# Nine buffers instead of three in the second of two passes over an adjacency matrix, six of them in memory that the first pass's operands held

## The diff under test

In the second pass the groups go round through nine places instead of three. Six new places, each of the size of one `a_full` buffer, are the lower and the upper halves (column blocks 0 to 7, and 8 to 15) of `x_hi`, `z_hi` and `z_lo`. The first three groups of the second pass go into the lower halves, and may be loaded when the first pass has done with column block 7 in its last row block (for `z_hi` and `z_lo`, also when z is whole up to block 7); the next three go where they went before, `a_full`; then three into the upper halves, once the first pass has ended. A group's load is issued where its place becomes free, and never ahead of an earlier group's; at one place of ScalarE's program there can now be several groups.

```diff
+NALL = 9
-    landed = [64 * (n // NBUF + 1) for n in range(len(groups))]
-    loads_at = {g.first + g.units: groups[g.n + NBUF] for g in groups[:-NBUF]}
+    n_first = sum(not g.second for g in groups)
+    in_order = [3, 4, 5] + [(n_first + k) % NBUF for k in range(NBUF)] + [6, 7, 8]
+    place, before, landed, held = [], [], [], {}
+    for g in groups:
+        k = in_order[(g.n - n_first) % NALL] if g.second else g.n % NBUF
+        before.append(held[k][-1] if k in held else None)
+        held.setdefault(k, []).append(g)
+        place.append(k)
+        landed.append(64 * len(held[k]))
+    loads_at, at = {}, 0
+    for g in groups[NBUF:]:
+        if before[g.n]:
+            at = max(at, before[g.n].first + before[g.n].units)
+        loads_at.setdefault(at, []).append(g)
...
-        x_hi = sb("x_hi", [P, NB, UT, D], F32R)
-        z_hi = sb("z_hi", [P, NB, UT, D], F32R)
-        z_lo = sb("z_lo", [P, NB, UT, D], F32R)
+        in_x_hi, x_hi = two("in_x_hi", "x_hi", [P, NB, UT, D])
+        in_z_hi, z_hi = two("in_z_hi", "z_hi", [P, NB, UT, D])
+        in_z_lo, z_lo = two("in_z_lo", "z_lo", [P, NB, UT, D])
...
+        def room(g):
+            k = place[g.n]
+            if k < NBUF:
+                return a_full[:, k, :]
+            half = NB // 2 * ((k - NBUF) // 3)
+            there = (in_x_hi, in_z_hi, in_z_lo)[k % 3]
+            return there[:, half:half + NB // 2].rearrange("p c t d -> p (c t d)")
...
         def load_half(queue, g, half):
-            k = g.n % NBUF
-            if g.n >= NBUF:
-                past = groups[g.n - NBUF]
-                queue.wait_ge(mul_done, past.first + past.units)
+            k = place[g.n]
+            if before[g.n]:
+                queue.wait_ge(mul_done, before[g.n].first + before[g.n].units)
+            elif k >= NBUF:
+                last = NB // 2 * ((k - NBUF) // 3 + 1) - 1
+                queue.wait_ge(mul_done, last_use[last] + 1 if last < NB - 1 else ends[NB - 1] + 1)
+                if k % 3:
+                    queue.wait_ge(z_ready, min(last + 1, NB - 1))
+            buffer = room(g)
...
             for u in range(-HI_AHEAD, NU + TAIL):
-                if u in loads_at:
-                    if loads_at[u].n < NB // 2:
-                        load_x(act, loads_at[u], 1)
-                    load_half(act, loads_at[u], 1)
+                for g in loads_at.get(u, []):
+                    if g.n < NB // 2:
+                        load_x(act, g, 1)
+                    load_half(act, g, 1)
```

More of the change, by code:

```diff
@@ L173, in build @@
         fin = ps("fin", [P, 2, 2, B])
-        chunk_loaded = [[sem(f"chunk_loaded{k}_{t}") for t in range(UT)] for k in range(NBUF)]
+        chunk_loaded = [[sem(f"chunk_loaded{k}_{t}") for t in range(UT)] for k in range(NALL)]
         turned = sem("turned")
@@ L208, in wide @@
             return ap.unsqueeze(2).to_broadcast([P, UT, D])
+        def room(g):
[5 more added lines that the diff above has]
+            return there[:, half:half + NB // 2].rearrange("p c t d -> p (c t d)")
         def unit_of(a, unit):
             g = unit.group
-            size = STRIPS * g.units * Q
-            rows = a[:, g.n % NBUF, 0:size].rearrange("p (s k) -> p s k", s=STRIPS)
+            rows = a[:, 0:STRIPS * g.units * Q].rearrange("p (s k) -> p s k", s=STRIPS)
             return rows[:, :, unit.at * Q:(unit.at + 1) * Q]
@@ L219, in pair_of @@
             size = STRIPS * g.units * Q
-            rows = a[:, g.n % NBUF, 0:size].rearrange("p (s k) -> p s k", s=STRIPS)
+            rows = a[:, place[g.n], 0:size].rearrange("p (s k) -> p s k", s=STRIPS)
             return rows[:, :, unit.at * Q:(unit.at + 2) * Q].rearrange("p s (t k) -> p t s k", t=2)
@@ L276, in load_half @@
                 for q in (2 * half, 2 * half + 1):
-                    dst = a_full[q * Q:(q + 1) * Q, k, t * 4 * wide_k:(t + 1) * 4 * wide_k]
+                    dst = buffer[q * Q:(q + 1) * Q, t * 4 * wide_k:(t + 1) * 4 * wide_k]
                     src = a_chunks[g.r // 4, g.r % 4, t, g.cols[0] // 4, q]
@@ L325, in multiply @@
                         pe.wait_ge(turned, UT * (g.n + 1))
-                    product(dst, x_full[:, c, t, :], unit_of(a_full, unit), start=start
+                    product(dst, x_full[:, c, t, :], unit_of(room(g), unit), start=start
                             ).then_inc(mul_done, 1)
@@ L330, in multiply @@
                 hi = a_hi[:, pair % NHI, t % 2, :]
-                lo = unit_of(a_lo, unit)
+                lo = unit_of(a_lo[:, place[g.n], :], unit)
                 if unit.both and t == 0:
@@ L433, in turn @@
             def turn(g, t):
[L434 to L437, removed]
+                size = Q * g.units * 4
+                dve.wait_ge(chunk_loaded[place[g.n]][t], landed[g.n])
+                chunk = room(g)[:, t * size:(t + 1) * size]
+                nc.vector.transpose(chunk, chunk).then_inc(turned, 1)
             def low(unit):
```

## What the kernel has to compute

```python
# layer 0
agg = relu((adj @ x) @ W_agg)
s   = sigmoid(w)[:, None]
x   = layernorm(x + s * agg + (1 - s) * x)
# layer 1
adj_norm = adj / sum(adj, axis=1, keepdims=True)
x   = layernorm(x + relu(adj_norm @ (x @ weight)) + 1e-4)
```

## Where the time went without the edit

| | |
|---|---|
| median of 3 runs | 1742.52 us (1737.73 to 1749.77) |
| profiled execution, its time / its span | 1748.32 us / 1746.5 us |
| PE busy | 1657.3 us (95%) |
| DVE busy | 1268.8 us (73%) |
| POOL busy | 580.4 us (33%) |
| ACT busy | 302.1 us (17%) |
| HBM read / written | 419.40 MB / 8.13 MB |

### Its profile

The page is one execution under the profiler, slowest core; times in us unless marked ns, Lnnn a source line. Parts: engine busy times, 40 slices in busy tenths (PEclk is TensorE's granted clock), DMA queues, the critical chain, the costliest instruction groups (busy, mean ns, idle before and its releaser), DMA issues.

```text
span 1746.5 us, 17195 instructions
## 1 busy us (share of the span) xinstructions
PE 1657.3 (95%) x5312; PEld 982.0 (56%) x5312; DVE 1268.8 (73%) x1085; ACT 302.1 (17%) x401; POOL 580.4 (33%) x922
## 2 busy tenths in 40 slices
PE   5899999999999999999999999999999899899995
PEld 2344554655666667677777878885344344344442
DVE  4666776787777878788788878896666666566664
ACT  0000110221122222233333333431000000000000
POOL 2033033034041340404040414094063463363363
PEclk9999999999999999999999999999999999999998
DMA  9999999899889888888877787679999999999993
GB/s 270 319 290 275 278 272 276 243 262 247 211 236 254 227 225 214 228 218 211 226 197 202 189 219 187 186 192 239 262 288 291 269 296 290 246 292 300 281 312 102
DMA packets 475947, 428.84 MB, mean 246 GB/s; under 512 B 54288, under 2 KB 472976, under 8 KB 475856
## 3 DMA queue, kind: packets, MB, share of 16 engines
q1 hardware_dynamic: 235584, 207.98, 45.2%
q10 hardware_dynamic: 235440, 207.92, 44.2%
q0 software_dynamic: 4832, 11.84, 2.2%
HBM read 419.40 MB, written 8.13 MB: 245 GB/s over the span
## 4 chain that ended last, share of the span: by engine, by line
PE 72%; DMA 14%; ACTq 6%; DVE 4%; issue 2%; ACT 1%; POOL 1%; SPq 0%; POOLq 0%
PE sums L305 71%; DMA a_full<-adj 13%; ACTq L279 5%; DVE a_full L437 2%; DVE a_lo L442 2%; PE fin L359 1%; ACTq L285 1%; ACT a_hi L376 0%; ACT act_out L404 0%; ACT part L390 0%; POOL sq L244 0%; SPq L279 0%; DMA y_out<-y 0%; POOL y_out L588 0%; POOL sq L241 0%
## 5 line engine op out<-in xcount | busy, mean ns | idle before, releaser
L437 DVE STREAM_TRANSPOSE a_full<-a_full 128x1024 f32<-128x1024 f32 (+1 forms) x800 | 969.6, 1217 | 411.5 <-DMA a_full<-adj 408.6
L305 PE MATMUL sums<-a_full,x_full 128*128 128x512 f32 x2176 | 959.0, 598 | 59.8 <-DVE a_full L437 59.7
L305 PEld LDWEIGHTS sums<-a_full,x_full 128*128 128x128 f32 x2176 | 412.0, 192 | 573.7 <-issue 561.8
L376 ACT ACTIVATE a_hi<-a_full 128x1024 fp32r<-128x1024 f32 x240 | 249.1, 1058 | 622.2 <-PE sums L305 291.5
L442 DVE TENSOR_TENSOR a_lo<-a_full,a_hi 128x1024 fp32r<-128x1024 f32 x240 | 314.8, 1312 | 43.2 <-ACT a_hi L376 43.2
L544 POOL DMA_DIRECT2D partial<-part x15 | 9.9, 658 | 612.2 <-ACT part L390 612.2
L305 PE MATMUL sums<-a_hi,x_lo 128*128 128x512 f32 x480 | 198.4, 413 | 3.1 <-ACT a_hi L376 3.0
L305 PE MATMUL sums<-a_lo,z_hi 128*128 128x512 f32 x480 | 193.6, 403 | 7.6 <-DVE a_lo L442 7.6
L305 PE MATMUL sums<-a_lo,x_hi 128*128 128x512 f32 x480 | 191.5, 399 | 0.0
L305 PE MATMUL sums<-a_hi,x_hi 128*128 128x512 f32 x480 | 190.1, 396 | 0.0
L305 PE MATMUL sums<-a_hi,z_hi 128*128 128x512 f32 x480 | 188.6, 393 | 0.0
(11 more groups left out here) (58 smaller groups left out, 557.4 us busy)
## 6 DMA issues: line engine op xcount, KB each, us to landing
a_full<-adj SPq DMA_DIRECT2D x1536, 128.0 KB, 5.4
a_full<-adj ACTq DMA_DIRECT2D x1536, 128.0 KB, 6.3
a_full<-adj SPq DMA_DIRECT2D x64, 64.0 KB, 3.6
a_full<-adj ACTq DMA_DIRECT2D x64, 64.0 KB, 4.3
partial<-part POOLq DMA_DIRECT2D x15, 256.0 KB, 5.7
part<-partial POOLq DMA_DIRECT2D x15, 256.0 KB, 6.8
y_out<-y POOLq DMA_DIRECT2D x60, 64.0 KB, 5.4
x_full<-x SPq DMA_DIRECT2D x32, 64.0 KB, 10.0
```

The costliest lines, as they stand in the source:

```text
L305: return nc.tensor.matmul(dst, left, right, start=start, stop=False, skip_group_check=True)
L376: nc.scalar.activation(high_of(pair), pair_of(a_full, unit), ACT.Copy).then_inc(hi_done, 1)
L437: nc.vector.transpose(place, place).then_inc(turned, 1)
```

## On the chip

Run time went down by 0.88%.

The change made the kernel 0.9% faster: 1728.70 us (median of 5, 1722.82 to 1731.65) against 1742.80 us (median of 5); the ratio is 0.9912, 95% interval 0.9884 to 0.9940. The profiled execution took 1723.88 us, with a span of 1722.1 us against 1746.5.

A forecast was written before the change was run, and what follows sets the result against it. Two close limits on the second pass: TensorE, 1199 + 8 + 482 + 6 + 19 = 1714 us, and transfers, 514 us to 1681 plus 30 = 1711. Together they gave about 1718, range 1700 to 1739.

The forecast's parts named there:

- TensorE and the transfers take turns in waiting with three buffers: Second pass before the change: it takes 547 us, and TensorE running out behind transfers loses about 45 us of them.
- three groups, 21 us of transfers, landing ahead of the second pass: End of first pass: three groups, 6.3 MB, 21 us at 300 GB/s, land ahead, from about 1167 us on.
- a second limit close by: Second pass transfers: some 153 MB from 1167 us at 297 GB/s take 514 us; last group and tail end at 1711.
- stops TensorE twice: ScalarE's four groups of issues in a row cost TensorE 8 us after block 9 and some 6 at the pass's end.
- A wait of ScalarE for z up to block 7: After block 9: ScalarE must wait for z until 1174 us, so its next `a_hi` copy comes near 1183.
- TensorE's own work of the second pass: Second pass: 544 units at 0.86 us, 468 us, with 16 dense layers near 0.9 us some 482 us.
- the tail behind the last products: End of the second pass, behind the last products: some 19 us.
- By TensorE alone: Whole kernel by TensorE's limit: 1199 + 8 + 482 + 6 + 19 = 1714 us.
- The 4 us added for two limits close together: Whole kernel: TensorE's limit at 1714 us and the transfers' at 1711, close together, were taken to give about 1718.

## Review

### Why the prediction was right in its range and too hopeful by 11 us

The main cause of the measured outcome: with nine buffers TensorE no longer waited for the turn-round of three (a buffer freed, its load issued, landed and transposed), and ScalarE's issue of the added loads, in a row and ahead of work that TensorE needed, gave more than half of that back. With the six new buffers taken only after the first pass, and ScalarE's issues where nothing waits behind them, the kernel took 1700.5 us, 45 less than before by the medians. The change as it stands took 1728.7. With ScalarE's issues moved to other places of its program, and nothing else, it took 1701.9.

In the two profiled executions the second pass, without its own stop, was 49 us shorter, and the stops cost 26.

1. *That TensorE and the transfers take turns in waiting with three buffers, some 45 us in all, and that depth ends it.* Right: 49 us in the profiled executions. Over the 390 us from 1260 on, TensorE idled for 30 us before and for none after; over the whole second pass before, for 33. Some 8 more of the 49 were a granted clock of 0.98; the remaining 8 the rows do not split. With the depth alone, all new places taken only after the first pass, the kernel took 1700.5 us, a ratio of 0.975 (0.9715 to 0.9784). Which part of the turn-round counts most no run tells: on the chain of waits before, from 1260 to 1650 us, the landing of transfers has 32%, ScalarE's issuing 7% and VectorE's transposes 3%. A number of buffers between three and nine was not tried.

2. *That three groups, 21 us of transfers, landing ahead of the second pass are part of the gain.* Wrong. With the head start alone, three buffers behind it and both queues issuing, the kernel took 1744.0 us, ratio 0.999 (0.9962 to 1.0019); and with nine buffers the time was 1701.9 us with the three groups ahead and 1700.5 without them. What the runs fit is that a lead is kept only if there are buffers to keep it in: when the fourth group waits for the first of three buffers again, TensorE is back in the same cycle.

3. *That the transfers set a second limit close by, 297 GB/s and an end at 1711.* Wrong. The rate before, 259 to 303 GB/s, was read as what the DMA engines can do; it was in part what three buffers let them do. With nine, they ran at 317 GB/s over 390 us in the kernel after, and at 331 with the depth alone, and TensorE did not wait for them once. The DMA share would not have shown it: it stood at 1.05 before and 1.09 after, so a share over 1 did not mean that no more would go through. Where their limit lies was not tested.

4. *That ScalarE, issuing its halves of four groups in a row (32 issues) ahead of a copy that TensorE needs, stops TensorE twice, for 8 and 6 us.* The mechanism was right and the size was half: 14 forecast, 26 measured.
   - An issue was taken at 0.46 us, but the first 32 in a row took 18.6 us (1165.74 to 1184.34), 0.58 each, and TensorE had run out of work 8.3 us after their start, not 9: it stopped for 11.5 us, not 8.
   - At the end of the first pass the copy of the last row block's sum came 19 us after the last product, not 15, and TensorE waited 10.4 us for it, not 6.
   - Behind each stop the granted clock was below full, 0.83 and 0.86 over 14 us each, which cost 4.5 us more and was not in the sum at all.
   - A wait of ScalarE for z up to block 7, which had been put into the first stop, did not arise: the issue that needed z began at 1174.16, just when the issues ahead of it were through, while eleven blocks of z were whole by 1175.2, so the eighth near 1170.

5. *That TensorE's own work of the second pass takes 482 us, and the tail behind the last products 19.* Right within 3 us: from the end of the first pass at 1211.0 to the span's end are 511 us, and less the second stop (12.3) 499, against 501.

6. *The sum.* By TensorE alone the forecast was 1714; with 26 in the place of 14 it is 1726, and the run's earlier start of 2 us makes 1724, beside a span of 1722.1. The 4 us added for two limits close together had no cause; that they made up for a third of the missing 12 was luck, and the two wrong steps, the lead and the second limit, did little harm because they entered the forecast only there. So the forecast of 1718 was 4 us short of the span of the profiled execution. The other 7 of the 11 us are 1.8 from a span to the time of its execution (1723.88) and 4.8 from there to the median (1728.70), which the forecast did not reckon with. The end fell within the stated 1700 to 1739, and under 1% faster, where over 1% had been held the likeliest.

### What to carry to other kernels

Where one engine waits for loads and the DMA engines look full, more depth may still bring what a head start cannot: look whether loads wait for buffers, and whether the rate is higher in a stretch where they don't. An engine that computes and also issues transfers does both in order: before adding loads to its program, add up their issue time, at the pace of a long row (here 0.58 us an issue, not 0.46), against the lead of its next product, and put them where nothing waits behind them. And a stop of TensorE is to be charged with the lower clock behind it, not with the wait alone.

### What the runs showed of the hardware that was not expected

- Issuing is not at a fixed price. Of a row of 32 issues of ScalarE the first eight took 3.70 us (0.46 each) and the last eight 6.01 (0.75 each); in the run in which SyncE issued both halves of six groups an issue took 1.05 us over 16. What sets the price was not tested.
- The early groups came faster by two queues than by one. From 1200 to 1260 us the kernel with ScalarE's issues moved had 334 GB/s; with both halves of the six early groups on SyncE's queue it had 257, at the same DMA share (1.12 and 1.13). In that second run the rate stood near 210 for whole stretches (slices of 2.75 us from 1180 on):

```profile
GB/s 214 210 211 297 322 221 209 210 244 311 350 223 195 200 261 324 346 257 206 274 215 314 278 208 203 202 243 294 291 209 209 206 211 219 217 201 179 117 175 216
```

  The Trainium skill, SBUF — State Buffer, section "Door 1: The DMA port swizzle", says that the bandwidth of a transfer depends on how many of 16 ports its partitions reach, and that partitions 0 to 63 reach one half of them; half of its 435 GB/s would be 218 as an estimate. The level near 210 agrees with that, since SyncE wrote eight transfers in a row to one side; but writing to both sides by turns (a single run) raised the mean only to 264, so it is at most a part.
  The Trainium skill, DMA: Bandwidth & Descriptors, section "Issuing engines are not separate DMA queues", says that issuing from several engines saves only the sequencers' time, which is usually small beside the transfer. That time is not small here: at 0.46 us for an issue of 128 KB (131072 bytes) one queue carries at most 285 GB/s, an estimate from these runs, under the 334 of two. It does not explain all of the difference: by turns to both sides SyncE needed 0.85 us an issue, and the rate was 264. The cause of that was not found.
- After 11.5 us without a product TensorE came back at the lower of its two levels (1.2 GHz): its products stand 0.43 us apart instead of 0.24, and the granted clock of the first 4.5 us is 0.50. The timeline of TensorE in the kernel after, on both sides of the first stop, and the window behind it:

```profile
1173.38 0.40 PE L334 MATMUL sums<-a_lo,z_hi 128*128 128x512 f32 x1
1173.62 0.40 PE L334 MATMUL sums<-a_lo,x_hi 128*128 128x512 f32 x1
1185.55 0.79 PE L334 MATMUL sums<-a_hi,x_lo 128*128 128x512 f32 x1 [11.54 <-ACT a_hi L405]
...
1186.57 0.63 PE L334 MATMUL sums<-a_hi,z_lo 128*128 128x512 f32 x1
1187.00 0.63 PE L334 MATMUL sums<-a_hi,z_hi 128*128 128x512 f32 x1
```

```profile
1185.50:1190.00 4.50, 4.45 (x11) 3.48 (x12) 4.47 (x4) 1.90 (x3) 0.00 (x0) 0.50 1.11 344
```
